# Attention and expert layer: uncut products with the values, factor transposes placed apart, and written-out orders for three engines

## What was changed

In the first three pairs the products with the values of a tile are one unit (before, tiles of more than two blocks of keys had two). The transpose of the factor, which followed the last of these products at once, becomes a unit of its own, `F`, with a wait of its own for the bank. The order of the units on TensorE, ScalarE and VectorE is written out as one string for each engine, a letter for each unit, and the projections for the next pair stand at new places between the scores. On ScalarE, `E` is the exponential of a row, `J` a projection's copy and `U` the copy of the products; on VectorE, `C` is the multiplication by the factor and `A` the addition. The split of the transposes' copies between the two engines stays. ScalarE's copy of the products waits for the products as well as for the factor. The last pair keeps its order, with the factor behind the products.

```diff
--- before.py
+++ after.py
@@ -69,8 +69,6 @@
 
 
     last_use = [max(s for s in range(NT) if ORDER[s] // BT >= c) for c in range(NC)]
-    project_at = {12: [(K, 3), (Q, 3)], 14: [(K, 2), (Q, 2)], NT: [(K, 1), (Q, 1)], NT + 1: [(K, 0), (Q, 0), (V, 3)],
-                  NT + 2: [(V, 2), (V, 1), (V, 0)]}
 
 
 
@@ -97,7 +95,7 @@
     ACT_LAG = {"scores": 0.1, "turn": -0.3, "times_v": -0.15, "project": -0.3}
     DVE_LAG = {"turn": -0.2, "times_v": -0.4, "times_wo": 0.2}
 
-    def pair_units(last, lag, scaled=False):
+    def pair_units(lag, scaled=False):
 
         placed = []
         for s in range(NT + 3):
@@ -112,8 +110,6 @@
                     stages.append([("scale", s - 2, 0, 0, len(pv_groups(s - 2)))])
             if s >= 3:
                 stages.append([("times_wo", s - 3, 0, 0, 0)])
-            if not last:
-                stages.append([("project", w, 0, c, 0) for w, c in project_at.get(s, [])])
             for k, units in enumerate(stages):
                 for i, x in enumerate(units):
                     place = s + (i + PLACE.get(x[0], 0.5)) / len(units) + lag.get(x[0], 0.0)
@@ -140,6 +136,45 @@
         for after, x in pairs:
             units = ahead(units, after, x)
         return units
+
+
+    def score_units(s):
+        return [unit("scores", s, h, c, w) for h in range(2) for c, w in chunks[s]]
+
+    def turn_units(s):
+        return [unit("turn", s, h, c, w) for h in range(2) for c, w in chunks[s]]
+
+    def pieces(s):
+        return [unit("times_v", s, 0, 0, len(chunks[s]))]
+
+    PROJECT_BEHIND = ((64, Q, 3), (72, Q, 2), (73, K, 3), (77, Q, 1), (80, K, 2), (80, Q, 0), (80, K, 0), (80, K, 1), (80,
+                      V, 3), (80, V, 1), (80, V, 0), (80, V, 2))
+    PE_ORDER = ("SSSSSTSTSSTSTSFSSTVVTSTSSFSTTSSTWSTSTWSTSTSFVVTSTSTSSSTWTSTSFTVTTSSSWSTFTSSTSTSSTSTSTSTFVTWTSTSTSSTS"
+                "STSTSFTVTSWTSTSSTSTWSTVTFTSSTSTFSTVTSWTSTSTSTSTSSTVTWSTFSTSSTSTSTSTSFWTSTTSVTSSTSTFSSTWTSVVTSTFSTTWS"
+                "TSWTSSFVVSTWTFSFVSWW")
+    ACT_ORDER = ("EEETETEETUETEUTETEUTTETETUTETTETTUETETTUTETEUTTETEUTTTTETJUETUTETETJTETJETUEJTEUETUETJJTJJEUJETJUUJJ")
+    DVE_ORDER = ("SSSSSTSSSTSSSSTSSCTSCSTSSTSASASTSCSSTSSTSASTSCSTSSSTSSTSSTSASTSCSSTSTSSTSASSSCSTTSCSTSASSTSTCATSSSTS"
+                 "STSATSTSSSSCTSSTASSTSCTSATSSSTSSTCSTASCSSTCSSTASASTSCSATCCAA")
+
+    def woven(order, **queues):
+
+        queues = {k: iter(q) for k, q in queues.items()}
+        units = [next(queues[k]) for k in order]
+        assert all(next(q, None) is None for q in queues.values())
+        return units
+
+    all_scores = [x for s in range(NT) for x in score_units(s)]
+    all_turns = [x for s in range(NT) for x in turn_units(s)]
+    all_pieces = [x for s in range(NT) for x in pieces(s)]
+    FILL_UNITS = []
+    for n in range(len(all_scores) + 1):
+        FILL_UNITS += [unit("project", w, 0, c) for at, w, c in PROJECT_BEHIND if at == n]
+        FILL_UNITS += all_scores[n:n + 1]
+    row_ends = [unit("scores", s, h, *chunks[s][-1]) for s in range(NT) for h in range(2)]
+    outs, scales = [unit("times_wo", s) for s in range(NT)], [unit("scale", s) for s in range(NT)]
+    WOVEN_PE = woven(PE_ORDER, S=FILL_UNITS, T=all_turns, V=all_pieces, W=outs, F=[unit("factor", s) for s in range(NT)])
+    WOVEN_ACT = woven(ACT_ORDER, E=row_ends, J=[x for x in FILL_UNITS if x[0] == "project"], T=all_turns[0::2], U=all_pieces)
+    WOVEN_DVE = woven(DVE_ORDER, S=[x for x in FILL_UNITS if x[:2] != ("project", V)], T=all_turns[1::2], C=scales, A=outs)
 
     START = [("project", w, 0, c, 0) for w, c in ((K, 0), (Q, 0), (K, 1), (Q, 1), (V, 0), (K, 2), (Q, 2), (V, 1),
                                                   (K, 3), (Q, 3), (V, 2), (V, 3))]
@@ -149,16 +184,16 @@
     t15a, t15b = (unit("turn", NT - 1, h, 0, 2 * P) for h in range(2))
     route_x, route_logits, route_counts = (unit("route", k, c=n0) for k in range(ROUTE_FILLS))
     s13, s14, s15 = unit("scores", NT - 3, 1, 1, 2 * P), unit("scores", NT - 2, 0, 0, 4 * P), unit("scores", NT - 2, 1, 0, 4 * P)
-    PE_UNITS = [pair_units(False, {}),
-                between(ending(pair_units(True, {}),
+    PE_UNITS = [WOVEN_PE,
+                between(ending(pair_units({}),
                                [t14a, wo12, route_counts, pv13, t14b, t15a, wo13, t15b, pv14, pv15, wo14, wo15]),
                         [(s13, route_x), (s14, route_logits)])]
-    ACT_UNITS = [pair_units(False, ACT_LAG),
-                 ending(pair_units(True, ACT_LAG),
+    ACT_UNITS = [WOVEN_ACT,
+                 ending(pair_units(ACT_LAG),
                         [unit("gate", c=n0), wo12, pv13, t14b, t15a, wo13, pv14, t15b, wo14, pv15, wo15])]
     sc13, sc14, sc15 = (unit("scale", s, w=1) for s in range(NT - 3, NT))
-    DVE_UNITS = [pair_units(False, DVE_LAG, True),
-                 between(ending(pair_units(True, DVE_LAG, True),
+    DVE_UNITS = [WOVEN_DVE,
+                 between(ending(pair_units(DVE_LAG, True),
                                 [wo12, unit("stats", c=n1), route_counts, sc13, t14b, pv14, wo13,
                                  t15a, t15b, pv15, unit("slots", c=n0), sc14, sc15, unit("norm", c=n1), wo14, unit("stats", c=n2),
                                  wo15, unit("stats", c=n3)]),
@@ -742,6 +777,7 @@
 
                 def unload(s):
 
+                    act.wait_ge(pv_done, p * NT + (ONE + s + 1))
                     act.wait_ge(factor_turned, p * NT + (s + 1))
                     act.wait_ge(wo_done, p * NT + (ONE + max(s - 1, 0)))
                     nc.scalar.activation(outT[s % 2][:, :], ps_o[s % 2][:, 0:P], ACT.Copy).then_inc(unloaded, 1)
@@ -754,7 +790,7 @@
                         exps(s, h, fill_of[x])
                     elif stage == "turn":
                         move(s, h, c, w)
-                    elif stage == "times_v" and (c, w) == pv_groups(s)[-1]:
+                    elif stage == "times_v" and w == len(chunks[s]):
                         unload(s)
                     elif stage == "turn_x":
                         x_across(c)
@@ -1429,9 +1465,14 @@
                                                   start=(j == 0), stop=(j == t))
                     if j == t:
                         mm.then_inc(pv_done, 1)
-                        pe.wait_ge(factor_ready, p * NT + (s + 1))
-                        turn(ps_o[s % 2][:, 2 * P:3 * P],
-                             rden_b[s % 2][:, :, :].rearrange("p h e -> p (h e)")).then_inc(factor_turned, 1)
+                        if p == PAIRS - 1:
+                            turn_factor(s)
+
+                def turn_factor(s):
+                    pe.wait_ge(acc_done, p * NT + (ONE + max(s - 1, 0)))
+                    pe.wait_ge(factor_ready, p * NT + (s + 1))
+                    turn(ps_o[s % 2][:, 2 * P:3 * P],
+                         rden_b[s % 2][:, :, :].rearrange("p h e -> p (h e)")).then_inc(factor_turned, 1)
 
                 def times_wo(s):
                     pe.wait_ge(out_ready, p * NT + (ONE + s + 1))
@@ -1474,6 +1515,8 @@
                         turn_probs(s, h, c, w)
                     elif stage == "times_v":
                         times_v(s, c, w)
+                    elif stage == "factor":
+                        turn_factor(s)
                     elif stage == "times_wo":
                         times_wo(s)
                     elif stage == "turn_x":
```

## The computation

```python
t = tokens * rsqrt(mean(tokens * tokens, -1) + eps) * rms_w
gates = sigmoid(t @ w_gates)
q, k, v = t @ wq[h], t @ wk[h], t @ wv[h]          # for each head h
score = where(causal, (q @ k.T) * DH ** -0.5, -max)
attn = softmax(score)
out = (attn @ v) * gates[:, h]
pred_values = sum over h of out @ wo[h]
x = layernorm(x + pred_values)
x = layernorm(x + experts(x))
```

## Where the time went without the edit

| | before |
|---|---|
| time, median of 3 runs | 637.29 us (637.23 to 639.49) |
| the profiled execution, an execution of its own: its time by the profile, first to last instruction (the span) | 653.7 us |
| busy share of the span: TensorE, its weight loads | 95%, 77% |
| busy share: VectorE, ScalarE, GpSimd | 70%, 59%, 27% |
| granted clock of TensorE, mean | 0.996 |
| chain that ended last: TensorE's share | 81% |
| from the first projections of the values for the next pair to those of the pair after it (142.66 to 260.58 us) | 117.92 us |

### Profiler output for the unedited kernel

How to read it: one execution, slowest core, us unless ns; L and a number is a source line. 1 busy time by engine, 2 the same in 40 slices (tenths; PEclk the granted TensorE clock), 3 DMA queues, 4 the chain that set the end, 5 groups by cost and what they waited for, 6 DMA issues and landing times.

```text
span 653.7 us, 14829 instructions
## 1 busy us (share of the span) xinstructions
PE 624.1 (95%) x5285; PEld 505.0 (77%) x5285; DVE 460.0 (70%) x1511; ACT 385.5 (59%) x815; POOL 177.0 (27%) x304
## 2 busy tenths in 40 slices
PE   8899999999999999999999999999999998989894
PEld 5688887778888876888887688888875677888772
DVE  5978766768776677787767687876778753666534
ACT  6766655667655567755656776655645213666643
POOL 5121011123101012311011231011226663666650
PEclk9999999999999999999999999999999998999999
DMA  7579991149990013999001210000019212222215
GB/s 154 119 148 165 167 130 30 37 106 171 167 165 13 2 33 89 13 4 4 1 3 34 59 40 1 3 1 1 2 54 346 67 46 66 74 74 75 70 53 177
DMA packets 102696, 48.42 MB, mean 74 GB/s; under 512 B 45008, under 2 KB 95344, under 8 KB 102624
## 3 DMA queue, kind: packets, MB, share of 16 engines
q1 hardware_dynamic: 99264, 42.13, 44.8%
q0 software_dynamic: 2528, 5.22, 2.4%
q10 hardware_dynamic: 832, 0.14, 0.1%
HBM read 14.71 MB, written 24.36 MB: 60 GB/s over the span
## 4 chain that ended last, share of the span: by engine, by line
PE 81%; DVE 6%; ACT 5%; issue 3%; DMA 2%; POOL 1%; DVEq 0%; another core or an unknown queue 0%; POOLq 0%; SPq 0%; ACTq 0%
PE ps_o L1428 19%; PE ps_t L1290 18%; PE ps_s L1394 11%; PE ps_s L1396 10%; PE ps_s L1596 5%; PE ps_s L1495 3%; PE ps_o L1290 2%; PE ps_o L1440 2%; PE ps_o L1585 2%; PE ps_s L1301 2%; PE ps_s L1298 2%; PE ps_t L1509 2%; DVE q_hl L881 1%; ACT k_h L672 1%; DVE w_now L1233 1%
## 5 line engine op out<-in xcount | busy, mean ns | idle before, releaser
L1290 PE MATMUL ps_t<-ident,probs 128*128 128x128 f32 x1104 | 172.8, 273 | 4.4 <-ACT probsT L739 2.0
L1290 PEld LDWEIGHTS ps_t<-ident,probs 128*128 128x128 f32 x1104 | 135.8, 140 | 43.7 <-issue 8.1
L728 ACT ACTIVATE probs<-probs,nmax 128x128 f32<-128x128 f32 (+15 forms) x128 | 153.4, 1199 | 22.9 <-DVE nmax L1063 15.9
L1086 DVE COPY probsT<-ps_t 128x512 f32<-128x512 f32 (+3 forms) x160 | 91.2, 570 | 98.8 <-PE ps_t L1290 97.4
L739 ACT ACTIVATE probsT<-ps_t 128x512 f32<-128x512 f32 (+3 forms) x160 | 89.4, 559 | 97.0 <-PE ps_t L1290 95.8
L1394 PE MATMUL ps_s<-k_h,q_hl 128*128 128x512 f32 (+3 forms) x320 | 141.3, 445 | 0.4 <-DVE q_hl L881 0.4
L1428 PE MATMUL ps_o<-probsT,v_sb 128*64 128x128 f32 x2176 | 140.0, 277 | 0.0
L581 POOL TENSOR_TENSOR rden<-rsum,minus_one 128x2 f32<-128x2 f32 x64 | 44.5, 695 | 346.1 <-ACT probs L728 333.4
L1058 DVE TENSOR_SCALAR_CACHE_REDUCE probs<-ps_s 128x512 f32<-128x512 f32 x192 | 127.8, 686 | 0.3 <-issue 0.3
L1428 PEld LDWEIGHTS ps_o<-probsT,v_sb 128*64 128x64 f32 x2176 | 116.8, 137 | 14.3 <-issue 12.0
L1396 PE MATMUL ps_s<-k_l,q_hl 128*128 128x512 f32 (+3 forms) x320 | 116.8, 366 | 0.0
(11 more groups left out here) (196 smaller groups left out, 742.6 us busy)
## 6 DMA issues: line engine op xcount, KB each, us to landing
x_sorted<-zeros SPq DMA_DIRECT2D x68, 258.0 KB, 8.7
k_h<-k_h SPq DMA_DIRECT2D x32, 128.0 KB, 2.3
k_l<-k_l SPq DMA_DIRECT2D x32, 128.0 KB, 2.3
w_all<-in_L_ffn_W SPq DMA_DIRECT2D x2, 2048.0 KB
xg<-x_sorted SPq DMA_DIRECT2D x47, 65.0 KB
act_s<-y_rows SPq DMA_DIRECT2D x3, 512.0 KB, 6.1
x_acc<-in_L_attn_tokens SPq DMA_DIRECT2D x4, 256.0 KB, 4.4
out<-x_acc SPq DMA_DIRECT2D x3, 256.0 KB, 2.3
```

The source lines that it names most:

```text
L728: nc.scalar.activation(probs[s % 2][h][:, 0:w], probs[s % 2][h][:, 0:w], ACT.Exp, bias=nmax[:, row], scale=-1.0, accum_out=rsum[:, row]).t ...
L1086: nc.vector.tensor_copy(probsT[s % 2][h][:, c * BT:c * BT + w // P, :].rearrange("p n i -> p (n i)"), ps_t[1][:, 0:w]).then_inc(moved1, 1)
L1290: return nc.tensor.transpose(dst, src, ident[:, :])
```

## A guess before measuring

TensorE was taken to bound the first three pairs; 1.9 + 0.4 - 0.5 us gave 1.8 us a pair, 5.5 us in three, less about 1 us for new waits: 637.3 - 4.5, about 632.8 us, between 628 and 639 us in 8 of 10.

## Timing with the edit

Faster: a run takes 2.7% less time than it did.

The kernel takes 620.24 us (median of 4 runs, 619.91 to 620.77) for 637.26 us before: 17.0 us less, a ratio of 0.9725 with a 95% interval of 0.9711 to 0.9738. That is more than three times the forecast gain of 4.5 us, and outside the range.

The account below looks back on a forecast made before the run.

Parts of the forecast that it names:

- fewer changes between kinds of matmul: TensorE, first three pairs: fewer runs of products, scores and projections, net of dearer factor transposes, save 1.8 us a pair, 5.5 us.
- the price of a run: TensorE entering products with the values: 0.16 us more than entering a score; 12 fewer runs save 1.9 us a pair.
- the waits: TensorE waits only 1.2 us a pair, little to win; about 1 us lost as products await their moved transposes.
- TensorE bounds the pairs: First three pairs of heads: TensorE is busy for 95% of the span, so it bounds the kernel.
- fewer runs of scores: TensorE: runs of scores and projections fall from 84 to 69 a pair, estimated 0.03 us each, 0.4 us less.
- The factor's transpose apart from the products: TensorE: 16 factor transposes among scores and other transposes cost 0.02 to 0.05 us more each, 0.5 us back a pair.
- strongest rival: ScalarE's and VectorE's new orders hold up a bank: 4 us new TensorE idle a pair, 644 us; chance of slower 0.15.

## Looking back

### Why the prediction was wrong

The prediction had 4.5 us less, by 5.5 us from fewer changes between kinds of matmul and 1 us lost to new waits. The kernel became 17.0 us faster (637.26 to 620.24 us). The main cause is that TensorE makes 12 runs of products with the values in a pair where it made 24 (a run is a row of these products without other matmuls between), and that each run costs about 0.30 us apart from its streaming: with 21 runs put back in the three pairs and the lists of the other engines kept, the kernel took 626.57 us, 6.3 us more. Twelve runs fewer at 0.30 us in three pairs are 10.8 us. The other 6 us are time in which TensorE stood still in the old orders and no longer does, some 2.4 us a pair less 0.86 us of new waits in all; that is read from the starts in the traces, and no run removed it alone. The two parts hang together: in the old orders fewer runs saved nothing.

Two terms of the prediction failed: the price of a run, which was taken as 0.16 us, and the waits, which were taken as a loss of 1 us with nothing to win. The first is some 5 us of the 12.5 us between forecast and result, the second some 7 us.

- That TensorE bounds the pairs, and that a large part of the gain lies in how often it changes between products and other matmuls, was right.
- The price of a run was mis-sized: 0.16 us, where 0.30 us was measured. The prediction took the entry alone (four transposes ahead of products take 0.53 us, ahead of a score 0.36 us) and read 28 products as a stream of 60 ns each. About half of that entry is not the run's: ahead of a projection four transposes take 0.44 us, and a score behind transposes gives the difference back, as the next point shows. That leaves 0.09 us at the entry. Runs of two lengths show what the prediction left out: 28 products in 1.680 us before and 64 in 3.645 us after give 54.6 ns each and 0.15 us in every run; and transposes behind a run take 0.41 us for 0.36 us. Together that is the 0.30 us. The term was 1.9 us a pair and is 3.6 us. The Trainium skill's page TensorEngine Tiling (Array Packing), section Tiling Modes, "Key Properties", says that changing the tiling mode drains TensorE. The products here use halves of the array (128x64) between matmuls on all of it, and the trace agrees, with that 0.15 us in each run; what part of it is the drain no run here shows.
- The gain from fewer runs of scores was estimated at 0.03 us each. No run shows this term, and the starts show next to nothing: four transposes ahead of a score take 0.36 us for 0.44 us ahead of a projection, and the first score matmul behind them 0.32 us for 0.23 us behind another score. The two nearly cancel.
- The waits were the other wrong term. The prediction took the 1.2 us a pair in the view of waits as all the standing still there was, held that little could be won there, and set 1 us aside for new waits. The starts show about twice as much: in one stretch near the end of a middle pair two output products take 1.17 us where they cost 0.22 us, four projections 2.34 us for 1.72 us, and four transposes 0.71 us for 0.44 us, and with smaller gaps it is some 2.4 us a pair. A modelled duration covers part of such a gap, and the view of waits lists only what is left. The new orders removed it in the pair compared. New waits did come, and their size of about 1 us was met: 0.86 us in three pairs. But they stand at the first score of a pair, behind DMA copies of the keys, and not where the prediction expected them, at products that wait for their transposes to be moved; so the size was met by luck. The run with 21 more runs of products fits this: with 19 runs a pair it is still 11.2 us faster than the kernel before with 24, and five runs a pair account for 4.5 us, which leaves 6.7 us.
- The factor's transpose apart from the products was priced as a loss of 0.5 us a pair, an estimate. Summed by starts it went from 1.60 to 1.81 us. Put back behind the products in the new order, it made the kernel slower, 625.07 us: about 1.2 us a pair for the places where the products of two tiles no longer follow each other and for its own higher price there, and 1.5 us in all of longer waits for the keys at the start of a pair.
- The prediction's strongest rival was that the new orders of ScalarE and VectorE hold up a bank, which would end at 644 us. It did not happen here, but such holding up is real. With only the products uncut in the old orders the kernel took 639.73 us for 637.73 us: what the runs cost was saved, and a little more was lost in waits for ScalarE and VectorE. With ScalarE's copies of the projections later in its list it took 683.58 us. So the order is what let the fewer runs count.

How the 6 us divide among the new orders of the three engines was not measured: neither the new TensorE order with the old lists of the other two, nor the reverse, was run. Nor were all 24 runs put back in the new orders; their price is carried over from 7 in a pair.

The share of busy time hid all of this. In a middle pair TensorE was busy for 116.68 of 117.92 us before and for 111.73 of 112.15 us after. The Trainium skill's first page, Trainium Kernel Development and Optimization, section Performance Expectations, calls matmul busy time a bad metric since matmuls are pipelined, and names the busy share of the weight loads as a good one. The trace agrees: in the pair that share went from 95.31 us of 117.92 us (81%) to 96.34 us of 112.15 us (86%).

### What to carry to other kernels

Price a change between kinds of matmul by starts, from runs of at least two lengths: the slope is the stream, the intercept is what each run costs, and the entry and the follower come on top. Look for standing still by comparing the same instruction's start-to-start time in different places, not by the view of waits alone. Order the lists of the other engines together with fewer, longer runs: here fewer runs alone turned the whole saving into waits (639.73 us for 637.73 us).

### What the runs showed of the hardware

- A run of 128x64 products between matmuls on the whole array costs about 0.30 us beyond its stream of 54.6 ns for each product (21 more runs took 6.3 us more), while a change from transposes to scores costs nearly nothing: four transposes took 0.08 us less ahead of a score than ahead of a projection (0.36 and 0.44 us), and the score matmul behind them 0.09 us more than behind another (0.32 and 0.23 us).
- The first score of a pair started 0.09 us after the last DMA copy of its keys had landed, at every pair start of the kernel after but the first (at 251.51 us behind a landing at 251.42 us, in the middle one).
- In the run with ScalarE's copies of the projections later in its list, TensorE stood still for 2.77 us ahead of four transposes (first line below), and from 248.5 to 251.9 us the granted clock was 0.50, the level of 1.2 GHz; behind that it was 1.00 (2.4 GHz) again. The first score matmul in this stretch took 0.58 us to the next start, for its usual 0.32 us. Over the pair the granted clock was 0.96, for 1.00 in a pair of the kernel before:

```profile
248.21 0.83 PE L1290 MATMUL ps_t<-ident,probs 128*128 128x128 f32 x4 [2.77 <-DVE probsT L1086]
248.69 0.78 PE L1394 MATMUL ps_s<-k_h,q_hl 128*128 128x512 f32 x1
249.27 0.63 PE L1396 MATMUL ps_s<-k_l,q_hl 128*128 128x512 f32 x1
```
